# Turning eight running gates: an fp32 product with eight columns of the unit matrix in place of transposes of 104 rows

**Profiler page.** One profiled execution on the slowest core, in us unless ns is written; L12 is line 12 of the kernel. 1 busy time (PEld: TensorE's weight loads), 2 busy tenths in 40 slices (PEclk: granted clock), 3 DMA queues, 4 the chain that ended last, 5 costly groups with the idle time before them and its releaser, 6 DMA issues.

```text
span 768.2 us, 23902 instructions
## 1 busy us (share of the span) xinstructions
PE 735.6 (96%) x6940; PEld 671.0 (87%) x6940; DVE 559.6 (73%) x1315; ACT 547.3 (71%) x1643; POOL 498.3 (65%) x906
## 2 busy tenths in 40 slices
PE   5798999999999999999999999999999999999996
PEld 3577889999899899899999998899989999999995
DVE  5668998888888778755455444677877777777866
ACT  4677788888888887755555556577777777777664
POOL 1223448777877877447777775377777777777685
PEclk9999999999999999999999999899999999999999
DMA  6776445433434433332222221233333333333342
GB/s 254 242 200 171 125 116 151 117 111 110 113 113 123 122 95 85 81 86 67 70 66 66 69 66 31 69 90 91 90 92 92 102 100 96 97 98 93 89 109 63
DMA packets 105451, 81.12 MB, mean 106 GB/s; under 512 B 10056, under 2 KB 95549, under 8 KB 104899
## 3 DMA queue, kind: packets, MB, share of 16 engines
q1 hardware_dynamic: 101315, 72.11, 34.4%
q0 software_dynamic: 4096, 8.53, 4.1%
HBM read 45.74 MB, written 34.86 MB: 105 GB/s over the span
## 4 chain that ended last, share of the span: by engine, by line
PE 84%; DVE 8%; DMA 3%; issue 2%; ACT 2%; SPq 0%; DVEq 0%; ACTq 0%
PE acc L727 20%; PE arg L792 9%; PE misc L593 8%; PE misc L595 7%; PE misc L594 7%; PE arg L699 6%; PE sc L593 5%; PE sc L595 5%; PE sc L594 5%; PE acc L802 4%; PE misc L802 4%; DVE att L1179 1%; DMA val<-gates_by_part 1%; PE sc L784 1%; DMA values_by_level<-p 1%
## 5 line engine op out<-in xcount | busy, mean ns | idle before, releaser
L948 ACT ACTIVATE expo<-arg,negG 128x128 f32<-128x128 f32 x768 | 208.3, 383 | 52.0 <-PE arg L699 50.3
L727 PE MATMUL acc<-u,att 128*128 128x128 f32 x1536 | 190.2, 277 | 0.1
L727 PEld LDWEIGHTS acc<-u,att 128*128 128x128 f32 x1536 | 179.9, 192 | 0.6 <-ACT logit L899 0.4
L1179 DVE TENSOR_TENSOR att<-sc,expo 128x512 f32<-128x512 f32 x192 | 123.3, 683 | 15.5 <-ACT expo L948 8.3
L1017 ACT ACTIVATE att<-arg,b1t 128x128 f32<-128x128 f32 x288 | 82.0, 368 | 61.3 <-PE arg L792 61.3
L858 ACT CAST z_p<-misc 128x512 fp32r<-128x512 f32 x128 | 75.0, 586 | 51.3 <-PE misc L595 43.7
L1132 DVE TENSOR_TENSOR z_p<-misc,z_p 128x512 fp32r<-128x512 f32 x128 | 85.2, 684 | 17.9 <-ACT z_p L858 17.5
L1455 POOL TENSOR_TENSOR idle<-idle 1x1 f32<-1x1 f32 x194 | 38.9, 200 | 88.4 <-ACT rstd L866 39.9
L593 PE MATMUL sc<-z_p,xT_p 128*128 128x512 f32 x192 | 81.5, 424 | 0.1
L792 PE MATMUL arg<-att,w1cur 128*128 128x128 f32 x576 | 77.3, 277 | 1.1
L593 PE MATMUL misc<-xT_p,m_p 128*128 128x256 f32 x256 | 77.0, 301 | 0.6 <-DVE z_p L1132 0.6
(11 more groups left out here) (170 smaller groups left out, 1664.0 us busy)
## 6 DMA issues: line engine op xcount, KB each, us to landing
values_by_level<-p SPq DMA_DIRECT2D x64, 217.7 KB
val<-values_by_level SPq DMA_DIRECT2D x64, 217.7 KB
rows_by_slot<-rowst SPq DMA_DIRECT2D x4, 1188.0 KB, 7.3
xs<-rows_by_slot SPq DMA_DIRECT2D x72, 66.0 KB, 1.8
y_by_slot<-got SPq DMA_DIRECT2D x72, 64.0 KB, 1.5
out<-base SPq DMA_DIRECT2D x32, 128.0 KB, 1.9
w<-in_xT SPq DMA_DIRECT2D x2, 1024.0 KB, 8.4
wstage<-in_w SPq DMA_DIRECT2D x1, 2048.0 KB, 9.6
```

What stands on the lines that cost most here:

```text
L727: mm = nc.tensor.matmul(acc[:, qt, :], att[:, n, h, :], u[:, ks, h * D:(h + 1) * D], start=(h == 0 and n < 2), stop=(h == H - 1 and n != 1))
L948: ins = nc.scalar.activation(expo[:, m, h, :].rearrange("p (a c) -> p a c", a=2), arg[:, :, h, :], ACT.Exp, bias=negG[:, k, ks, h:h + 1])
L1179: nc.vector.tensor_tensor(att[:, n, 4 * half:4 * half + 4, :], sc[:, half], expo[:, m, 4 * half:4 * half + 4, :], ALU.mult).then_inc(mult_ ...
```

**Old kernel.**

| what | value |
| --- | --- |
| time, median of 3 runs | 772.12 us (771.39 to 772.32) |
| the profiled execution's own time | 770.07 us |
| span of its trace | 768.2 us |
| mean granted clock of TensorE | 0.991 |
| TensorE (PE) busy | 735.6 us, 96% |
| its weight loads (PEld) busy | 671.0 us, 87% |
| VectorE (DVE) busy | 559.6 us, 73% |
| ScalarE (ACT) busy | 547.3 us, 71% |
| GpSimd (POOL) busy | 498.3 us, 65% |
| chain of work that ended last | PE 84%, DVE 8%, DMA 3% |

**Task.**

```python
g = -jax.nn.softplus(x @ Wg.T + bg)              # b, t, 8 heads
G = jnp.cumsum(g, axis=1)
scores = jnp.einsum('bthd,bshd->bhts', q, k) * scale
Gh = G.transpose(0, 2, 1)
decay = jnp.exp(where(mask, Gh[:, :, :, None] - Gh[:, :, None, :], -inf))
A = scores * decay * lamw
y = jnp.einsum('bhts,bshd->bthd', A, v)
...
out = jnp.where((top1_idx == e)[..., None], ye, out)   # for each of the 8 experts
```

**Patch.**

`r_gt` no longer transposes all 104 rows of each half of `gsum`. It multiplies each half, as the stationary operand, by the last 8 columns of the 104x104 unit matrix, as an ordinary fp32 product, so that 128x8 come out and not 128x104. The two results lie side by side in the bank, and VectorE reads all of them and not 8 columns of each 104. The number of turns, their place in the order and what they wait for are the same.

```diff
@@ r_gt
                 for n in range(2):
-                    mm = nc.tensor.transpose(misc[:, bank(b, "GT"), n * ZR:(n + 1) * ZR], gsum[:, n * P:(n + 1) * P], ident[0:ZR, 0:ZR])
+                    mm = nc.tensor.matmul(misc[:, bank(b, "GT"), n * H:(n + 1) * H], gsum[:, n * P:(n + 1) * P], ident[0:ZR, GP:ZR], start=True, stop=True)
                 mm.then_inc(misc_full, 1)
@@ gates_out
-                src = misc[:, bank(b, "GT"), 0:2 * ZR].rearrange("p (a h) -> p a h", a=2)[:, :, GP:ZR]
+                src = misc[:, bank(b, "GT"), 0:2 * H].rearrange("p (a h) -> p a h", a=2)
                 nc.vector.tensor_scalar(negG[:, k], src, -1.0, None, ALU.mult).then_inc(misc_used, 1)
```

**Forecast.** TensorE was taken to bound the stretch where the gates are turned. A step of 0.39 us for 0.18, 0.21 more, times 32 is 6.7 us; less about a sixth for waits, 5.6 us added: 777.7 us, between 774.6 and 779.8.

**Outcome.** Run time went up by 0.65%.

| what | before | after |
| --- | --- | --- |
| time, median of 10 runs each | 772.31 us | 777.29 us (775.31 to 779.39) |
| ratio | | 1.0065, 95% interval 1.005 to 1.0081 |
| span of the trace | 768.2 us | 775.2 us |
| TensorE instructions, and as many loads | 6940 | 7004 |

The account below looks back on a forecast made before the run.

Parts of the forecast that it names:

- TensorE's stream sets the end where the gates are turned: Gate turns, 560 to 600 us: TensorE busy all 40.00 us at clock 1.00, so most stream changes reach the end.
- An fp32 product leaves two records, each with a load of the longer kind: Turn of gsum: 64 loads become 128, each 192 ns against 141.
- A load costs by its stationary columns, about 0.87 ns each, and 8 moving columns do not hide it: Turn's loads on TensorE: 0.11 us for 128 stationary columns, too long for eight moving columns to hide.
- The step would be 0.39 us, three open loads and the argument product's own: Turn to argument product: three open loads 0.33 us plus its short load 0.06, 0.39 in place of 0.18.
- Waits in the first half of the sequences would swallow about a sixth: First-half turns: some are followed by a wait that swallows the growth; about a sixth off 6.7 us, leaving 5.6.
- The strongest other way, loads that follow one another at a quarter of the distance, for 769.5 us: Turn's short products: four records take 0.1 us against 0.18, time falls 2.6 us to 769.5; faster given 0.1.
- VectorE's result is not needed soon: VectorE's reading stays 16 elements a partition; argument exponents need it only a body later, so nothing won behind TensorE.

**Why the prediction was right.**

The main cause of the 5 us is that the ordinary fp32 product loads its stationary side twice, and that these loads, not the moving columns, set the pace of TensorE's stream. An fp32 transpose has one load of 141 ns (mean record) for each half of `gsum`; the fp32 product has two of 190 ns, and they follow one another every 0.112 us, which 8 moving columns cannot cover. How much of this comes from the number of the loads and how much from their kind was not separated. The step, from the start of the turn's first record to the start of the argument product behind it, grew from 0.18 to 0.36 us, a body of the second half from 17.89 to 18.08 us, and 31 bodies make 31 x 0.19 = 5.9 us; measured were 777.29 - 772.31 = 5.0 us, and the interval of the ratio, 1.005 to 1.0081, is 3.9 to 6.3 us.

- *TensorE's stream sets the end where the gates are turned: right.* From 560 to 600 us it was busy for 40.00 of 40 us before and after, at a granted clock of 1.00, and the body grew by what the turn grew.
- *An fp32 product leaves two records, each with a load of the longer kind: right.* The trace after has 128 loads of 190 ns in place of 64 of 141 ns.
- *A load costs by its stationary columns, about 0.87 ns each, and 8 moving columns do not hide it: right.* With 72 stationary columns in place of 128 the step fell from 0.36 to 0.22 us, 0.83 ns a column, and the time to 771.82 us; with 104 moving columns in place of 8 the step was 0.42 us and the time 775.77 us, and three of its four distances were 0.11 us as with 8. The Trainium skill, in "TensorE: Matmul & The Clock Gate", section "LDWEIGHTS (loading the stationary operand)", gives a load as columns / 1.2 ns, set by the columns and not by the contraction rows, which would be an estimate of 107 ns for 128 columns and 60 ns for 72. The traces agree on the columns: 0.112 us from one load to the next at 128 columns, where the turn was made twice over, and 0.83 ns for each column that was taken away. Whether fewer of the 104 contraction rows would change it was not run.
- *The step would be 0.39 us, three open loads and the argument product's own: mis-sized.* It was 0.36. The three open loads are 0.33 us as forecast, and the argument product's own load added 0.03 us, not the 0.06 that was put down. This is 0.03 x 32 = 1.0 us too much.
- *Waits in the first half of the sequences would swallow about a sixth: not shown.* From 20 to 330 us TensorE stood idle for 310 - 297.71 = 12.3 us before and 310 - 296.49 = 13.5 us after, so its waits did not shrink in the profiled executions; from the first to the last turn of that half the time grew from 291.05 to 297.25 us, by 6.2 us, where 16 x 0.18 is 2.9. With the true step the sum without any deduction (0.18 x 32 = 5.8 us) lies inside the measured interval. The deduction of 1.1 us made up for the 1.0 us by which the step was too long, and that the end came out 0.4 us from the measured time is partly luck. Such sums did come out too long in two other kernels: with all 104 columns in the fp32 product 0.24 x 32 = 7.7 us against 4.6 us measured by the ratio (interval 3.2 to 5.9), and with each turn made twice over 0.63 x 32 = 20.2 us against 14.5 (13.1 to 15.9). In their traces 2.7 us of the excess were given back at the seam between the halves, where the distance from turn to turn was 20.5 us in both and 23.3 in the kernel before. The first half gave back nothing with 104 columns and 1.4 us with each turn made twice (8.7 us more than before, where 16 x 0.63 is 10.1).
- *The strongest other way, loads that follow one another at a quarter of the distance, for 769.5 us: refuted.* With each turn made twice over, the four more records cost 0.45 us a turn, 0.112 each.
- *VectorE's result is not needed soon: right.* VectorE's wait for the turn rose from 3.9 us in total to 9.9, and the body still grew by 0.19 us where TensorE's step grew by 0.18.

**What to carry to other kernels.**

Cutting the moving columns of a short fp32 operation saves little where the load of its stationary side is the longer part (here 0.06 us of 0.42 from 104 columns to 8): count the loads, their kind and their stationary columns, and see what moving work stands beside each to cover it. In this kernel an fp32 transpose of 104 rows is one short load and one record, and the ordinary fp32 product of the same operands is two long loads and two records, so replacing the first by the second doubled the turn. On an engine that is full, a step read from start to start in the timeline times the number of bodies (0.18 x 32) gave the change of the whole within its interval here. That is no rule: with each turn made twice over the same sum gave 20.2 us where 14.5 were measured, so such a sum has to be held against measured times.

**What the runs showed that was not expected.**

More work in TensorE's stream did not add up to the whole time at the seam between the halves, where the granted clock fell in some executions. Behind the experts TensorE waits once for a copy of ScalarE, for 2.33 us before the change. Here is busy time and granted clock (the third number from the end) in stretches behind that wait, first of the kernel before:

```profile
480.00:483.00 3.00, 1.25 (x3) 1.06 (x4) 2.97 (x8) 2.27 (x9) 1.70 (x3) 0.68 0.00 0
483.00:486.00 3.00, 3.00 (x13) 2.00 (x12) 0.74 (x3) 2.13 (x5) 1.78 (x3) 0.50 0.10 26
486.00:489.00 3.00, 3.00 (x34) 2.87 (x31) 1.62 (x2) 2.04 (x8) 0.00 (x0) 0.68 0.33 81
```

Then of the kernel after, where the wait was 2.12 us:

```profile
486.00:489.00 3.00, 1.44 (x3) 1.16 (x4) 2.86 (x7) 2.47 (x10) 1.73 (x3) 0.66 0.00 0
489.00:492.00 3.00, 3.00 (x32) 2.38 (x31) 1.38 (x3) 2.05 (x6) 1.58 (x3) 0.77 0.14 35
```

And of the kernel that makes each turn twice over, where it was 1.67 us:

```profile
486.00:489.00 3.00, 2.50 (x35) 1.94 (x33) 2.83 (x8) 0.51 (x1) 1.82 (x3) 1.00 0.00 0
489.00:492.00 3.00, 1.33 (x7) 0.88 (x6) 2.96 (x9) 2.09 (x8) 1.65 (x4) 1.00 0.00 0
492.00:495.00 3.00, 3.00 (x38) 2.57 (x37) 2.24 (x4) 3.00 (x10) 1.98 (x3) 1.00 0.06 16
```

A clock of 0.50 is the lower level, 1.2 GHz of 2.4: a pass of 512 columns took 0.43 us there before the change, from start to start, and 0.23 us at 1.00 with the turn made twice. The distance from the turn of this body to the next one was 23.3 us before, 21.8 after, and 20.5 with the turn made twice, although that kernel had the most to do in it. By the clock of these rows, the low clock cost, as an estimate, up to 3 x (0.32 + 0.50 + 0.32) = 3.4 us before and 3 x (0.34 + 0.23) = 1.7 us after; without it the distances would be 19.9, 20.1 and 20.5 us, in the order of the work. With 72 stationary columns the wait was 2.30 us, the clock fell to 0.53 from 486 to 489 us, and the distance was 22.0 us. With 104 moving columns the wait was 2.05 us, about as after, the clock stayed at 1.00 and the distance was 20.5 us, so the length of this one wait alone does not tell whether the clock falls; what else decides was not tried.

These are single executions. The two spans differ by 7.0 us where the medians differ by 5.0, because the profiled execution of the kernel before was a short one, 770.07 us against a median of 772.31. The seam is not the reason, as it took longer in the kernel before; in these two traces most of the growth, 6.2 us, lies in the first half. Of it some 1.5 us, by estimate, is clock as well: from 30 to 60 us the mean was 0.94 before and 0.89 after.
